# A decoder layer on one core: the opening reordered, matrix 2 partly settled on ScalarE, the turns written out

## Chip, cores and metric

The kernel runs on one core of a Trainium2 chip. The metric is the device time of one execution in microseconds (us). Engines are called by the profile's names: PE (TensorE), DVE (VectorE), ACT (ScalarE), POOL (GpSimd), SP (the engine that issues DMAs). Each runs its own instructions in order; semaphores connect them.

## What is computed

One decoder layer on x (4, 512, 512) with a context (4, 64, 128): a recurrent time-mixing block, a cross attention and a ternary-weight feed-forward block. Cut to what matters here:

```python
def attn(x, ...):                                # "front"
    delta = shift(x) - x
    z = tanh((x + delta * mu_x) @ Wx1).reshape(B, L, 5, 32)
    mr, mw, mk, mv, mg = einsum('blnr,nrd->blnd', z, Wx2)
    r, k, v, g = ((x + delta * m) @ W for m, W in ...)
    decay = exp(-exp(tanh((x + delta * mw) @ Ww1) @ Ww2 + bw))
    # per step: o = r . (S + bonus*k*v);  S = S * decay + k*v
    return (groupnorm(o) * silu(g)) @ Wo

def xattn(q, c, Wq, w_kc_q, w_kc_kv, W_qr, W_kr, Wo):   # "cross"
    # 16 heads; every product of weights alone can be multiplied out ahead
    scores = (q @ Wq.T @ w_kc_q @ W_qr) @ (rope(c) @ W_kr).T
    return softmax(scores) @ rope(c) @ w_kc_kv @ Wo.T

def weight_quant(w):                             # w_gate, w_up, w_down
    s = 1.0 / clip(mean(abs(w)), 1e-5)
    return clip(round(w * s), -1, 1) / s

def ffn(x, w_gate, w_up, w_down):                # "feed"
    h = silu(bitlinear(x, w_gate)) * bitlinear(x, w_up)
    return h_bitlinear(h, w_down)                # Walsh-Hadamard, 8-bit rounding
```

## The kernel before

The tokens are cut into eight chunks of 256 (four sequences, two halves). Chunk n passes through a front (attn) and a back (cross, then feed). The program is a sequence of nine turns. A turn `turn(scan, back, ahead, coming)` holds the second half of the front of chunk `scan` (the scans of its eight units, group norm, output), the back of chunk `back`, the first half of the front of chunk `ahead` (projections), and loads for `coming`. Turn 0 has only `ahead`, turn 1 has `scan` and `ahead` but no back, turns 2 to 7 have all of them, turn 8 ends with `ending`. Turns 2 to 5 are a hardware loop, `with eng.Fori(0, B - 2)`, of two turns, run twice on every engine. Every engine writes its own `turn` with the same calls in an order set by hand.

Turns 0 and 1 also carry work that is done once:

- **fold(pair)**, eight pairs of heads. PE multiplies the weights of a pair with the context: `fold_values` first makes kr, t and m (products of the pair's weights), then, once ACT has copied t and m out of their banks, four value blocks v and qt; `fold_scores` then makes four score blocks g. ACT copies kr, t, m, v and qt out (its `fold`), DVE copies g out (its `fold`), SP's `ship` stores them in two scratch tensors in HBM and loads the next pair's weights. Pairs 0 to 3 are folded in turn 0, pairs 4 to 7 in turn 1.
- **the quantization** of three matrices (8192 float columns on each of 128 partitions, 4 MB): m = 0 (gate), 1 (up), 2 (down). `load_raw` loads one; `magnitudes` (ACT) sums absolute values of 1024 columns per instruction; `weight_total` (PE) and `total` (DVE) make the scale, and raise `wrs_done`; then the columns are scaled and rounded (`scaled_raw`), clamped (`clamped`) and settled into bf16 (`settle`), in pieces. Before, DVE scales matrices 0 and 1, ACT matrix 2; DVE clamps and settles everything. Matrix 1's raw columns lie where the fold buffers were: its tail (columns 4096 to 8191) where the pairs' weights and values were, its head (0 to 4095) in `gv`, where the scores g were.

In turn 0, ACT's order before is `fold(1)`, `f_tanh`, `fold(2)`, `magnitudes(0, range(0, 6))`, `f_tanh_w`, `f_projected k`, `fold(3)`, `magnitudes(0, range(6, 8))`. `magnitudes` waits for the 4 MB of matrix 0.

**Banks.** PSUM has eight banks. `psum_jobs` lists which job uses which bank in which order, and each job waits until the one ahead in its bank has been read. In the front's list before, the reduction of the first four scan units, ("red", 0), shares bank 0 with the second half of the gate projection, ("g", 1), which DVE's `f_gate(p, 1)` must have read; the transposes xT 0 and 1 are in banks 0 and 2.

The names of the steps below: `f_reduce(n, u)` is PE's reduction of scan unit u (profile line L682), `f_bonus` L663, `project`, `k_scores` and other groups of matmuls L499, `mus` L622, `weight_total` L581; on DVE the scan is L1639, the product after it L1657, `f_gate` L1602, `blend` L1586, `scaled_raw` L1489, `clamped` L1493, `settle` L1500, `total` L1472; on ACT `magnitudes` L1063 and `scaled_raw` L1070; on SP `repeat_values` L418, `ship` L388 and L391, `load_raw` L378.

## Time and profile before

| | |
|---|---|
| time, median of 3 runs (lowest, highest) | 1141.09 us (1140.85, 1142.51) |
| the profiled execution's own time | 1141.01 us |
| its span, first to last instruction | 1139.2 us |
| mean granted TensorE clock | 0.971 |
| PE busy | 1039.7 us, 91% of the span |
| DVE busy | 875.1 us, 77% |
| ACT busy | 572.3 us, 50% |
| POOL busy | 313.8 us, 28% |

Busy shares are means over the whole span. The profile also gives them for any stretch, together with the granted clock, and for each instruction (or run of equal ones) its start, its duration, and in square brackets the idle time of the engine ahead of it and what ended that idle time. A clock of 1.00 is 2.4 GHz, 0.50 is 1.2 GHz.

### The profile page before, as it was taken

Reading aid. Unit: us, or ns where it says so; the run is one execution under the profiler, and the core shown is the slowest. Engines: PE = TensorE matmul, PEld = TensorE weight load, DVE = VectorE, ACT = ScalarE, POOL = GpSimd, SP = SyncE. Lnnn points to the kernel's source line nnn. Section 1 sums busy time; section 2 is a strip of 40 time slices with the busy share of each in tenths; the row PEclk is TensorE's granted clock in tenths of the full one; section 3 lists DMA queues with packets and bytes.
Section 4 is the critical chain, followed back from the end, with each engine's and each line's share of the span. In section 5 each row is a group of like instructions: output and inputs, shape, how many; then the busy total and the mean of one; then the engine's idle time right before and its main releaser. Section 6 shows DMA issues by size and latency. Waiting matters only on the chain.

```text
span 1139.2 us, 15420 instructions
## 1 busy us (share of the span) xinstructions
PE 1039.7 (91%) x5078; PEld 623.5 (55%) x5078; DVE 875.1 (77%) x1503; ACT 572.3 (50%) x1262; POOL 313.8 (28%) x212
## 2 busy tenths in 40 slices
PE   6968988598999999899999999999999999989786
PEld 4536546444675456635674467446754567335554
DVE  3339866997889878787798778978898788856694
ACT  3351457435564546354645555455645464457454
POOL 0005322443214420442136121631144204401000
PEclk9989998889999999999999999999999999999898
DMA  8976887352007210432036201620062105322001
GB/s 326 397 282 173 243 295 311 94 140 75 19 20 171 75 70 19 112 113 93 1 70 172 92 2 44 177 95 19 20 172 74 51 19 124 100 74 75 1 1 38
DMA packets 64147, 126.64 MB, mean 111 GB/s; under 512 B 6336, under 2 KB 39360, under 8 KB 60096
## 3 DMA queue, kind: packets, MB, share of 16 engines
q1 hardware_dynamic: 62048, 110.92, 31.9%
q10 hardware_dynamic: 2016, 14.68, 3.8%
q8 instruction: 44, 0.72, 0.3%
q14 instruction: 39, 0.32, 0.1%
HBM read 71.05 MB, written 20.97 MB: 81 GB/s over the span
## 4 chain that ended last, share of the span: by engine, by line
PE 63%; DVE 16%; ACT 7%; issue 6%; DMA 5%; POOL 2%; SPq 1%; DVEq 0%; ACTq 0%; POOLq 0%
PE bank L499 33%; PE bank L807 5%; PE bank L761 4%; PE bank L622 4%; PE bank L840 4%; DVE work L1639 3%; DMA work<-in_ffn 2%; PE bank L682 2%; PE bank L513 2%; PE bank L798 2%; POOL work L2055 1%; DVE work L1768 1%; DVE work L1769 1%; DVE work L1559 1%; PE bank L829 1%
## 5 line engine op out<-in xcount | busy, mean ns | idle before, releaser
L499 PE MATMUL bank<-work,wp 128*128 128x256 f32 (+2 forms) x960 | 222.4, 386 | 4.6 <-DVE work L1559 2.6
L499 PEld LDWEIGHTS bank<-work,wp 128*128 128x128 f32 (+2 forms) x960 | 171.8, 183 | 47.8 <-issue 16.4
L2032 POOL TENSOR_TENSOR work<-work 128x512 f32<-128x512 f32 x64 | 70.5, 1122 | 387.1 <-DVE work L1586 387.1
L2041 POOL TENSOR_TENSOR work<-work 128x1024 f32<-128x1024 f32 x60 | 142.4, 2375 | 99.7 <-DMA work<-work 99.7
L1639 DVE TENSOR_TENSOR_SCAN work<-bank,work 128x256 f32<-128x256 f32 x240 | 161.2, 733 | 9.7 <-POOL work L2041 3.9
L761 PE MATMUL bank<-gv,work 128*128 128x512 f32 x256 | 119.5, 604 | 2.3 <-ACT work L1196 2.1
L499 PE MATMUL bank<-wf,work 128*128 128x512 bf16 x512 | 116.7, 380 | 4.8 <-DVE work L1752 2.2
L499 PE MATMUL bank<-gv,work 128*128 128x512 f32 x256 | 117.2, 602 | 0.2
L1184 ACT ACTIVATE work<-bank,st 128x64 f32<-128x64 f32 x256 | 76.2, 323 | 70.3 <-DVE st L1702 69.9
L499 PEld LDWEIGHTS bank<-wf,work 128*128 128x128 bf16 x512 | 47.8, 98 | 68.5 <-DVE work L1752 5.8
L807 PE MATMUL bank<-wp,work 128*128 128x128 f32 x512 | 71.1, 288 | 12.8 <-ACT work L1229 12.8
L1769 DVE TENSOR_TENSOR work<-work 128x1024 f32<-128x1024 f32 (+1 forms) x80 | 82.1, 1026 | 0.0
L1768 DVE TENSOR_TENSOR work<-work 128x1024 f32<-128x1024 f32 (+1 forms) x80 | 80.7, 1008 | 1.8
L1657 DVE TENSOR_TENSOR work<-work,bank 128x1024 f32<-128x1024 f32 x64 | 78.0, 1219 | 1.7
L499 PEld LDWEIGHTS bank<-gv,work 128*128 128x128 f32 x256 | 46.8, 191 | 55.6 <-issue 55.3
L761 PEld LDWEIGHTS bank<-gv,work 128*128 128x128 f32 x256 | 45.5, 190 | 55.6 <-issue 51.7
L807 PEld LDWEIGHTS bank<-wp,work 128*128 128x128 f32 x512 | 64.9, 199 | 17.1 <-ACT work L1229 14.1
L1778 DVE TENSOR_REDUCE st<-work 128x1 f32<-128x512 f32 x64 | 43.5, 684 | 37.2 <-ACT work L1235 37.0
L1586 DVE TENSOR_TENSOR work<-bank,work 128x512 f32<-128x512 f32 x80 | 51.0, 684 | 22.9 <-PE bank L499 15.6
L622 PE MATMUL bank<-zx,wp 32*128 32x256 f32 x320 | 65.8, 395 | 2.4 <-DVE work L1586 1.5
L499 PE MATMUL bank<-wp,work 128*128 128x512 f32 x128 | 58.9, 613 | 7.0 <-POOL work L2055 7.0
L1220 ACT ACTIVATE work<-bank,st 128x512 f32<-128x512 f32 x64 | 43.1, 685 | 41.5 <-PE bank L499 35.1
(164 smaller groups left out, 1616.5 us busy)
## 6 DMA issues: line engine op xcount, KB each, us to landing
work<-work SPq DMA_DIRECT2D x240, 128.0 KB, 2.4
gv<-g_scratch SPq DMA_DIRECT2D x16, 1024.0 KB, 5.8
gv<-v_scratch ACTq DMA_DIRECT2D x14, 1024.0 KB, 5.1
wf<-in_pairs SPq DMA_DIRECT2D x7, 1792.0 KB, 8.4
v_scratch<-wf SPq DMA_DIRECT2D x64, 128.0 KB, 6.7
g_scratch<-gv SPq DMA_DIRECT2D x8, 1024.0 KB, 8.5
xin<-in_x SPq DMA_DIRECT2D x8, 512.0 KB, 3.9
work<-in_ffn SPq DMA_DIRECT2D x1, 4096.0 KB, 27.3
```

The lines of the kernel that those rows point to most:

```text
L499: last = mm(dst, l, r, start=(n == 0), stop=(n == len(pairs_) - 1), **kw)
L622: last = mm(job.bank[:, C * a:C * a + C], wx2[r:r + RLO, k // 4, (2 * j + a) * P:(2 * j + a) * P + P], zx[r:r + RLO, k, :], start=True, st ...
L761: last = mm(job.bank[:], cross(n).aT[i][:, h, :], gv[:, h // 4, h % 4, :], start=(h == 0), stop=(h == 7))
L807: last = mm(ps[:, a * P:a * P + P], hT[:, j % 2, a * P:a * P + P], had, start=True, stop=True)
L1184: last = f(cross(n).et[i][:, XL * head:XL * head + XL], job.bank[:, XL * h:XL * h + XL], ACT.Exp, bias=mx[:, q, h:h + 1], accum_out=sm[:, ...
L1586: v.tensor_tensor(mix[i % 2][:, 2 * j:2 * j + 2, :], ps[:].rearrange("p (a t) -> p a t", a=2), delta[:, 2 * j:2 * j + 2, 1:C + 1], ALU.mul ...
L1639: last = v.tensor_tensor_scan(S[:, vv, 1:C + 1], decay.bank[:, C * m:C * m + C], vrep(n, u)[:, vv, :], S[:, vv, 0:1], ALU.mult, ALU.add)
L1657: v.tensor_tensor(S[:, :, 0:C], S[:, :, 0:C], r.bank[:, C * m:C * m + C].unsqueeze(1).to_broadcast([P, 4, C]), ALU.mult).then_inc(s["rs_re ...
L1768: v.tensor_tensor(dst[:, g, 0, :], src[:, g, 0, :], src[:, g, 1, :], ALU.add)
L1769: v.tensor_tensor(dst[:, g, 1, :], src[:, g, 0, :], src[:, g, 1, :], ALU.subtract).then_inc(s["bfly"], 1)
L2032: g.tensor_tensor(a, a, xT[:, 2 * j:2 * j + 2, 1:C + 1], ALU.add).then_inc(s["mixed"], 1)
L2041: g.tensor_tensor(kv, kv, kT[:, m, :].unsqueeze(1).to_broadcast([P, 4, C]), ALU.mult).then_inc(s["kv_ready"], 1)
```

## The change

- **Banks**: xT 0 and 1 in banks 2 and 0; ("red", 0) in bank 3 (which `f_gate(p, 0)` frees), "rkb" and ("red", 1) in bank 0.
- **Start**: the rotary tables are a DMA of their own, issued with the context ahead of the first pair's weights; the rest of the constants comes after these. PE waits for the constants only behind `fold(0)`.
- **Turn 0**: `fold_values(2)` goes ahead of `mus(w, k)` on PE, `fold_scores(2)` behind `mus(v)`. ACT does all of matrix 0's magnitudes behind `fold(3)` (three, then `f_decay`, then five). `weight_total(0)` goes behind the v projection. ACT, not DVE, scales matrix 0, in two halves. The kr, t and m of pair 4 (`fold_low(4)`) go to the end of turn 0, on ACT between `f_gate(0)` and `f_gate(1)`.
- **Turn 1**: the rest of pair 4 right behind `f_reduce(0)`, pairs 5 to 7 in parts between the reductions; DVE copies each pair's scores right behind the scan that precedes. SP's `ship` is split likewise, with `repeat_values` of one unit between the parts. The load of matrix 1's tail is issued inside `ship(7)`, ahead of the store of pair 7's scores. Matrix 2 is loaded in whole only once matrix 0 is settled. ACT's magnitudes of matrix 1 are split, `deviation` and `normalised` of the back come later; DVE blends w, k and r before `total(1)`; the last piece of matrix 1 is scaled by ACT.
- **Matrix 2**: pieces in the order 4096, 0, 2176, 6144. Pieces 0 and 1 are clamped and settled by DVE in turn 1, piece 1 between the scans of units 0 and 1. Pieces 2 and 3 are clamped by DVE in turn 2 behind the scans of units 2 and 3, and settled by ACT there, behind the first and the fourth set of exponentials.
- **Loop**: `Fori` is replaced by a Python loop, so all nine turns are written out on every engine.

```diff
-    front = [(0, "xT", 0), (2, "xT", 1), (0, "z"), ...
+    front = [(2, "xT", 0), (0, "xT", 1), (0, "z"), ...
-             (1, "decay"), (3, "rkb"), (0, "red", 0), (3, "red", 1), ...
+             (1, "decay"), (3, "red", 0), (0, "rkb"), (0, "red", 1), ...
...
-            with eng.Fori(0, B - 2) as b:
+            for b in range(B - 2):
...
 # SP
+                if pair == NPAIR - 1:
+                    for w in range(2):
+                        sp.wait_ge(s[f"v_out{w}"], 128 * (NPAIR // 2))
+                    load_raw(1, 4096, 8192, "raw1_tail_in")
...
                     ship(6)
-                    sp.wait_ge(s["wq_done"], SETTLED[0, 0])
-                    load_raw(2, 0, 3072, "raw2_low_in")
                     ship(7)
...
                     load_raw(1, 0, 4096, "raw1_head_in")
                     sp.wait_ge(s["wq_done"], SETTLED[0, 7168])
+                    load_raw(2, 0, 3072, "raw2_low_in")
                     load_raw(2, 3072, 8192, "raw2_high_in")
...
 # ACT
+            def settled_raw(m, j):
+                act.wait_ge(s["quant"], CLAMPS[m, j])
+                lo, hi = RAW[m][j]
+                f(wf[:, m, lo:hi], raw_cols(m, lo, hi), ACT.Identity, bias=unmagic).then_inc(s["wq_done"], 1)
...
-                    act.wait_ge(s["wq_done"], len(SETTLED))
-                    k_exp(k, SCORES[0:2])
+                    k_exp(k, SCORES[0:1])
+                    if settle_now:
+                        settled_raw(2, 2)
+                        act.wait_ge(s["wq_done"], SETTLED[2, 2176])
+                    k_exp(k, SCORES[1:2])
...
-                    magnitudes(0, range(0, 6))
...
                 if fold_now:
                     fold(3)
-                    magnitudes(0, range(6, 8))
+                    magnitudes(0, range(0, 3))
                 if ahead:
                     f_decay(p)
+                if fold_now:
+                    magnitudes(0, range(3, 8))
+                if quantize_now:
+                    magnitudes(1, range(2, 4))
+                    scaled_raw(1, RAW[1][3:4])
+                    magnitudes(2, range(0, 2))
...
 # DVE, turn 1
-                    scale_shift(n, sk, "b", 2, 0)
-                    quantize(1, 0, 2048)
-                    quantize(1, 2048, 4096)
+                    quantize(1, 0)
+                    quantize(1, 1)
...
-                    quantize(1, 6144, 8192)
+                    quantize(1, 2)
+                    stats(number(coming), coming)
                     total(2)
-                    last_quantized(0)
-                    last_quantized(1)
+                    quantize(1, 3)
+                    scale_shift(n, sk, "b", 2, 0)
+                    quantize(2, 0)
...
                     f_gate(p, 0)
+                if quantize_now:
+                    quantize(2, 1)
+                if ahead:
                     f_states(p, *ahead, 1)
                     f_gate(p, 1)
                     f_outputs(p, ahead[1], 1)
-                if quantize_now:
-                    last_quantized(2)
-                    last_quantized(3)
```

PE's order in turn 1, which the diff spreads over many conditions, was reductions 0, f_bonus, 1, fold(4), 2, 3, fold(5), 4, 5, fold(6), 6, 7; it becomes 0, fold_values(4), f_bonus, 1, fold_scores(4), 2, fold_low(5), 3, fold_values(5), 4, fold_scores(5), fold_low(6), 5, fold_values(6), fold_scores(6), 6, fold_low(7), 7.

## Rows read from the trace of the kernel before

**Rows 1.** Busy time by stretch: start:end, length, PE, PEld, DVE, ACT, POOL, clock, DMA share, GB/s.
```profile
0.00:110.70 110.70, 83.33 (x359) 54.49 (x359) 51.83 (x96) 37.48 (x70) 18.73 (x17) 0.94 0.83 298
110.70:166.13 55.43, 50.97 (x289) 28.64 (x289) 46.83 (x76) 26.93 (x49) 20.21 (x11) 0.97 0.83 262
166.13:233.52 67.39, 48.77 (x189) 35.14 (x189) 52.33 (x71) 37.71 (x56) 23.23 (x13) 0.81 0.62 204
...
354.28:474.62 120.34, 117.59 (x590) 70.46 (x589) 100.31 (x180) 62.67 (x143) 38.38 (x26) 1.00 0.28 78
474.62:598.21 123.59, 117.64 (x589) 70.47 (x589) 99.30 (x174) 62.67 (x143) 38.34 (x26) 1.00 0.29 79
```

**Rows 2.** Timeline of PE, turn 0: start, duration, instruction, [idle ahead, releaser].
```profile
39.68 4.29 PE L622 MATMUL bank<-zx,wp 32*128 32x256 f32 x24 [0.85 <-ACT zx L1105]
...
44.91 1.91 PE L528 MATMUL bank<-work,wf 128*128 128x256 f32 x4
...
60.60 1.03 PE L528 MATMUL bank<-work,wf 128*128 128x256 f32 x4
...
74.03 3.72 PE L513 MATMUL bank<-wf 128*128 128x512 f32 x4 [11.12 <-ACT wf L1038]
...
110.70 0.64 PE L682 MATMUL bank<-work,wp 128*32 128x256 f32 x8 [4.39 <-DVE work L1602]
```

**Rows 3.** Timeline of ACT, turn 0.
```profile
65.44 1.06 ACT L1063 ACTIVATE work<-work 128x1024 bf16<-128x1024 f32 x1 [11.92 <-DMA work<-in_ffn]
...
92.95 0.60 ACT L1123 ACTIVATE work<-bank 128x512 f32<-128x512 f32 x1 [2.86 <-PE bank L499]
```

**Rows 4.** Timeline of DVE: the first scan.
```profile
102.03 2.68 DVE L1639 TENSOR_TENSOR_SCAN work<-bank,work,xs 128x256 f32<-128x256 f32 x4
```

**Rows 5.** Timeline of PE, turn 1, from the last reduction to the output.
```profile
147.21 0.64 PE L682 MATMUL bank<-work,wp 128*32 128x256 f32 x8 [1.89 <-DVE work L1657]
...
150.93 1.08 PE L694 MATMUL bank<-work,wp 128*64 128x256 f32 x8 [2.05 <-ACT work L1155]
...
166.13 7.15 PE L499 MATMUL bank<-wp,work 128*128 128x512 f32 x16 [0.52 <-POOL work L2055]
```

**Rows 6.** Timelines of SP and ACT: matrix 1's head and tail.
```profile
171.09 0.35 SPq L378 DMA_DIRECT2D gv<-in_ffn  x1
...
176.45 1.06 ACT L1063 ACTIVATE work<-wf 128x1024 bf16<-128x1024 f32 x1 [6.52 <-DMA wf<-in_ffn]
...
181.35 1.06 ACT L1063 ACTIVATE work<-gv 128x1024 bf16<-128x1024 f32 x1 [0.21 <-DMA gv<-in_ffn]
```

**Rows 7.** Timelines of DVE, ACT and PE, end of turn 1.
```profile
186.62 0.17 DVE L1472 TENSOR_REDUCE st<-bank 128x1 f32<-128x8 f32 x1 [1.48 <-PE bank L581]
...
195.40 1.28 DVE L1586 TENSOR_TENSOR work<-bank,work 128x512 f32<-128x512 f32 x2
...
212.12 4.18 ACT L1070 ACTIVATE work<-work,wp,st 128x2176 f32<-128x2176 f32 x2 [9.87 <-DVE st L1476]
...
220.31 2.68 DVE L1639 TENSOR_TENSOR_SCAN work<-bank,work 128x256 f32<-128x256 f32 x4
...
229.04 1.08 PE L682 MATMUL bank<-work,wp 128*32 128x256 f32 x8 [13.65 <-DVE work L1602]
...
229.95 3.29 DVE L1493 TENSOR_SCALAR work<-work 128x1920 f32<-128x1920 f32 x1
```

**Rows 8.** Groups of equal instructions by form: count, busy us, mean ns.
```profile
L1489 DVE TENSOR_SCALAR wf<-wf,st 128x2048 f32<-128x2048 f32 x2 | 3.5, 1741 | 0.0
...
L1493 DVE TENSOR_SCALAR work<-work 128x2048 f32<-128x2048 f32 x2 | 2.4, 1219 | 0.0
```

**Rows 9.** Timelines of PE and DVE in turns 3 and 4.
```profile
387.52 0.69 DVE L1674 TENSOR_TENSOR work<-work,bank 128x512 f32<-128x512 f32 x1 [0.77 <-PE bank L682]
...
389.13 1.04 PE L595 MATMUL bank<-wp,work 128*128 128x128 f32 x8
...
478.23 1.09 PE L725 MATMUL bank<-wp,work 128*128 128x128 f32 x8 [2.98 <-issue]
```

More of the change, by code:

```diff
@@ L537, in fold_values, with values @@
                 last.then_inc(job.full, 1)
+            def fold_values(pair):
+                u = pair % 2
+                wox = part(u, "wo").rearrange("p (h n) -> p h n", h=2)
+                wq = part(u, "wq").rearrange("p (h n) -> p h n", h=2)
+                def values(h, bp):
+                    job = pair_use(pair, f"v{h}{bp}")
+                    pe.wait_ge(job.freed, job.before)
+                    mm(job.bank[:], vlow[u][:, C * h + bp * P:C * h + bp * P + P], wox[:, h, :], start=True, stop=True
+                       ).then_inc(job.full, 1)
                 pe.wait_ge(*pair_read(pair, "t"))
@@ L572, in fold @@
             def fold(pair):
+                fold_low(pair)
                 fold_values(pair)
@@ L917, in turn @@
                 if quantize_now:
-                    fold(6)
+                    fold_values(6)
+                    fold_scores(6)
                 if cross_now:
@@ L1023, in fold, with fold_low @@
             def fold(pair):
-                q, u = pair // 2, pair % 2
-                def values(a):
-                    job = pair_use(pair, f"v{a // 2}{a % 2}")
-                    act.wait_ge(job.full, job.before + 1)
-                    if a == 0 and q > 0:
-                        act.wait_ge(s[f"v_out{u}"], 128 * q)
-                    f(vst[u][:, a, :], job.bank[:], ACT.Copy).then_inc(job.freed, 1)
+                fold_low(pair)
+                fold_values(pair)
+            def fold_low(pair):
+                u = pair % 2
                 job = pair_use(pair, "kr")
@@ L1041, in fold, with fold_values, values @@
                 f(mp[u], job.bank[:, 0:2 * XR], ACT.Copy).then_inc(job.freed, 1)
+            def fold_values(pair):
+                q, u = pair // 2, pair % 2
+                def values(a):
+                    job = pair_use(pair, f"v{a // 2}{a % 2}")
+                    act.wait_ge(job.full, job.before + 1)
+                    if a == 0 and q > 0:
+                        act.wait_ge(s[f"v_out{u}"], 128 * q)
+                    f(vst[u][:, a, :], job.bank[:], ACT.Copy).then_inc(job.freed, 1)
                 values(0)
@@ L1319, in turn @@
                     deviation(p, sf, "f", 1, 0)
-                    for pair in range(4, 7):
-                        fold(pair)
+                    fold(5)
+                    fold(6)
+                    fold_low(7)
                 if fold_now:
```

215 lines of the change are left out of this document (132 added, 83 removed).

## Prediction

> **What bounds the kernel now.** I read the busy time by stretch first. From turn 3 on PE works 117.6 of 120.3 us at full clock [rows 1]: these turns are PE's, and nothing done once matters there. The idle time lies in turns 0 and 1: to 110.70 us PE has 27.4 idle of 110.7, then 4.5 of 55.4, then 18.6 of 67.4, the last stretch at a clock of 0.81 [rows 1]. That is some 50 us, and the change works there. The timeline of PE says who holds it. In turn 0: 11.12 us for ACT's copy of pair 3's products, and 4.39 for DVE's `f_gate(1)` ahead of the first reduction [rows 2]. In turn 1: 1.89, 2.05 and 0.52 [rows 5], and at its end 13.65, again for `f_gate(1)` [rows 7]. One more gap is outside the opening: 2.98 us, released by nothing but issue, at the first k_turn of turn 4, where the hardware loop jumps back [rows 9]; that turn takes 123.59 where its neighbour takes 120.34 [rows 1].
>
> The sum goes by position: how much earlier each milestone comes.
>
> **Turn 0.** ACT stands in `magnitudes(0, 0..5)` behind the load of matrix 0 (first sum at 65.44 after 11.92 of idle, [rows 3]), and pair 3's m lies behind them. The new order puts fold(3) first: the 11.12 us go, and with them half of the 3.72 us that the next four matmuls took at half rate, 1.9 [rows 2]. The 0.85 us that `mus` waits for tanh is covered by fold_low(2) and fold_values(2), work that was there anyway, and the slow run at 44.91 (1.91 against 1.03 for the same four matmuls at 60.60) should go too, 0.9 [rows 2]. Together 14.7. Bounds: 12.0 if the last two stay, 15.5 if the rest of that slow stretch is full rate. The scaling of matrix 0 and its magnitudes now lie on ACT between the v projection and `f_gate(0)`. The first sum can start at 65.4 as before; fold(3)'s copies end about 66; eight sums of 1.18 and the decay's 0.9 end at 76.4, the v projection at 77.7, so `weight_total(0)` waits for nothing. ACT's scaling goes by two pieces, 4224 columns in 4.18 us (0.99 ns per column, [rows 7]), so 4.1 per half of 4096: ready at 82.5, DVE's clamp at 85, the first scan at 102.0 − 14.7 = 87.3 [rows 4]. Cover 2.4 us; gone, each us lands on the scan.
>
> The Trainium skill, ScalarE: Activation LUTs, "Rules for kernel authors", speaks against this edit: it sends adds and multiplications to VectorE. Its rule would have the 8192 columns cost more on ACT. The trace agrees on the direction: 0.99 ns per column on ACT [rows 7] against 0.85 on DVE for 2048 in 1741 ns [rows 8]. By its rule alone the edit is a loss of about 1.1 us of engine time; it is the free time of ACT that decides, and it is a rival below.
>
> fold_low(4) comes to PE behind the gate projection (2.7 us), the same work that left turn 1. On ACT it stands ahead of `f_gate(1)`, whose tanh waits for it: DVE's gate comes about 0.8 us later than its shift. In front of SP's `repeat_values` ship(3) now puts 4 MB of traffic behind matrix 0: 0 to 1 us. I take 14.2 for DVE's chain. The new bank of ("red", 0) lets the first reduction go after `f_gate(0)`, and pair 4's values lie behind it: the 4.39 of PE is filled [rows 2].
>
> The earlier context at the very start gives kr and t a start of some 1 us sooner, but m waits for the second part of pair 0's weights, behind the same bytes: nothing.
>
> **Turn 1 to f_out.** From the first scan (102.03) to the last reduction (147.21) DVE sets the pace: 45.2 us [rows 4, 5]. The new order alternates scans and copies of g; by my walk DVE waits about 3 us for `fold_scores` 4, 5 and 6, and loses the 2.2 us that it waits now for unit 6's values: 1 to 3 us longer, I take 2. Last reduction at 135.0. From there to f_out it is 18.9 us [rows 5]; fold_low(7), 2.7, now lies ahead of it and 1.8 of the 2.05 wait goes (fold(6)'s copies no longer stand before `f_sums(1)`): 14.4 to 15.1. f_out at 149.8 against 166.13: 16.3 earlier. Bounds 13 and 18.
>
> **f_out to turn 2.** Now `total(1)` comes at 187.1, right behind matrix 1's head, which landed at 181.3 (issued 171.09; the tail landed 4.9 earlier) [rows 6, 7]. From `total(1)` DVE works almost without a pause, 33.7 us, to the scan at 220.31 [rows 7]: DVE is the bound here, and the change takes from it. First the start: pair 7's values are stored by about 143.5, tail issued 146.5, landed 153.5; pair 7's scores queue behind it, head issued 155.5, landed 162.5 (2 MB take 4.9 by the distance of the two landings, and 2 to start). PE from f_out: 7.1 f_out, 3.9 `mus` w, k and v, 5.5 projections of w and k, 1.0 decay, and some 1.1 of waits for blends: 168.4; ACT then copies the decay 0.9, sums two pieces 2.4, and total follows 0.9 later: 172.6. If PE falls to half clock here as it does in the third stretch [rows 1], 4 us more; that is the upper bound, 177; the lower, 171. So `total(1)` is 14.5 earlier.
>
> From there DVE's chain loses blend r, 1.3 [rows 7]; one scaling, 1.7 [rows 8]; the second piece of matrix 2 (clamp and settle, 2.4 at 1.2 each, [rows 8]); and most of the 2.3 that it waits for ACT's scaling, since ACT scales while DVE is in matrix 1's last piece; and it gains 0.3 (`scale_shift`). A settle of 2048 columns beside a POOL product takes up to 2.1 more than alone, by the clamp of 229.95, 3.29 for 1920 columns where 2048 took 1.22 [rows 7, 8]: now it is paid once or twice, then too. 33.7 − 7.4 = 26.3; taken step by step in the new order it comes to 22.0 to 24.1, because of further waits of the old chain (the two blends' and `stats`' starts). I take 24.3, between. Then `f_gate(0)` is 5.1 after the scan's start, the moved piece 2.6 to 3.3, scan 1 and `f_gate(1)` 3.5: `f_gate(1)` ends at 172.6 + 24.3 + 11.6 = 208.5. f_reduce(0) and k_turn go before that, thanks to the new bank; f_bonus follows, 1.0 (1.9 at half clock), and the first k_scores at 210.0 against 233.52 [rows 1]: 23.5 earlier. ACT in the same time needs 2.1 + 9.4 + 1.8 + 1.6 us ahead of scaled piece (2, 0), 14.9 in all against DVE's 16.5 to `total(2)`: cover 1.6.
>
> **Turn 2.** DVE clamps two pieces without settling them, 2.4; ACT settles them, 1.9 each (0.99 ns per column), the first while it waits for the next maximum, the second ahead of the copy of at(0, 1), which PE waits for: 1. The values' load comes 1 later. Nothing else in the turn is new: it gives back 0 to 3, I take 1.5. Steady turns: the transposes' second half now waits for `f_sums(1)`, done at 388.2, and starts at 389.7 [rows 9]: covered by 1.4.
>
> **Loop.** Written out, the gap of 2.98 goes; the turn's excess is 3.25 [rows 1, 9]. I take 3.2, bounds 0 and 3.5.
>
> **Sum.** 23.5 − 1.5 + 3.2 = 25.2. Span 1139.2 − 25.2 = 1114.0; with the 1.8 outside it 1115.8 us. The profiled execution (1141.01) is within 0.1 of the median of the runs. Own range of this case: legs at their better ends 1109.5, at their worse 1121.
>
> **Rivals.**
> *ACT becomes the bound at the two ends* (the skill's rule as a mechanism): matrix 0's scaling ends after 85, or (2, 0)'s after DVE is ready, so the scan follows ACT. For it: covers of 2.4 and 1.6 only. Against: ACT is busy 37.7 of 67.4 there [rows 1]. Price 3 to 9, time 1121 to 1126.
> *The loads decide*: the head, behind pair 7's scores, behind the tail, lands 5 or more later than 162.5; cover to ACT's need (167) 4.5. For it: the DMA engines are busy 0.83 in the stretch ahead [rows 1]. Every us beyond goes on the path: 1121 to 1127.
> *More than forecast*: PE at full clock through turn 1 and the DVE chain at 22: 1104 to 1110.
> *Writing the loop out does nothing*: the 2.98 comes back elsewhere as instruction fetch; 1119.
> *Slower, by the banks*: in each of seven fronts xT's second half waits for `f_sums(1)`. Cover 1.4; to lose 25 us DVE's sum must be 5 us later in every turn, which is where it decides. DVE has 20 us of idle per turn against that [rows 1]. Price from there 1 us per turn and us: above 1141, say 1145.
>
> **Chances.** Forecast's case 0.50, ACT 0.14, loads 0.12, more 0.12, loop 0.05 (faster in all, 0.93). Banks 0.03; the rest, some collision that eats all, 0.04, three quarters of it no change. About 0.2% is what this kernel's runs can tell from no change. The range 1106 to 1126 takes in the first five cases but for their tails.
>
> **What would show it.** Right: no idle of 11 us near 63; the first reduction near 93 to 95; f_out near 150; `total(1)` near 173; the first k_scores near 210; all turns from 3 on at 120.3. Wrong: new gaps of PE ahead of reductions 3 to 6 above 5 us together; DVE waiting for ACT's scaling; ACT idle before matrix 1's sums; a steady turn above 121.

## The result, and the profile after

The changed kernel takes 1133.44 us in the median of 7 runs (1127.73 to 1135.06) against 1141.99 for the kernel before (7 runs): a ratio of 0.9898, 95% interval 0.9878 to 0.9918. It is faster, by 8.6 us between these medians and 11.6 by the ratio, where 25.2 was forecast: 1115.8 would have been a ratio of 0.978. The changed kernel ran twice more beside the experiments below and gave 0.9889 and 0.9873 (14.2 and 14.3 us between medians), with profiled executions of 1128.65 and 1131.32 us. The first one profiled, shown here, took 1135.06 (span 1133.3), the longest of its seven; where it differs from the other two, the text says so.

Busy time by stretch of the changed kernel, cut at the same milestones as [rows 1]: to the first reduction, to the last, to f_out, to the first k_scores of turn 2, then two turns.

```profile
0.00:93.22 93.22, 82.07 (x377) 55.48 (x377) 41.42 (x89) 45.48 (x74) 17.84 (x17) 0.96 0.95 352
93.22:140.30 47.08, 38.38 (x199) 19.41 (x199) 38.77 (x65) 16.79 (x30) 15.48 (x7) 0.89 0.84 257
140.30:157.43 17.13, 16.63 (x72) 8.39 (x73) 11.59 (x17) 9.76 (x18) 5.99 (x4) 0.82 0.38 88
157.43:227.51 70.08, 50.75 (x188) 36.38 (x189) 52.19 (x71) 39.49 (x57) 23.52 (x13) 0.79 0.62 208
...
350.48:470.57 120.09, 117.13 (x585) 70.47 (x588) 99.67 (x179) 62.72 (x143) 38.41 (x26) 1.00 0.28 80
```

The first reduction is 17.5 us earlier than in [rows 1], f_out 8.7, the first k_scores of turn 2 (227.51 against 233.52) only 6.0. So turn 0 gave what was forecast (the first reduction was expected near 93 to 95), and turn 1 gave two thirds of it back. (The other two profiles have the first k_scores at 224.28 and 227.03.) Steady turns stay at 120.1.

PE of the changed kernel, the lines that answer to [rows 2, 5, 7], with the slow group behind the first wait:

```profile
93.22 0.64 PE L702 MATMUL bank<-work,wp 128*32 128x256 f32 x8 [1.12 <-DVE work L1680]
...
108.38 0.64 PE L702 MATMUL bank<-work,wp 128*32 128x256 f32 x8 [2.84 <-DVE work L1735]
108.94 3.68 PE L554 MATMUL bank<-wf 128*128 128x512 f32 x4
...
123.81 1.08 PE L702 MATMUL bank<-work,wp 128*32 128x256 f32 x8 [2.84 <-DVE work L1735]
...
140.30 1.08 PE L702 MATMUL bank<-work,wp 128*32 128x256 f32 x8 [3.01 <-DVE work L1735]
...
216.18 1.08 PE L702 MATMUL bank<-work,wp 128*32 128x256 f32 x8 [9.16 <-DVE work L1680]
...
225.67 2.05 PE L683 MATMUL bank<-work,wp 128*128 128x256 f32 x4 [6.51 <-DVE work L1680]
227.51 4.11 PE L515 MATMUL bank<-gv,work 128*128 128x512 f32 x8
```

The 11.12 us of [rows 2] are gone. In their place stand three waits of 2.84, 2.84 and 3.01 us for DVE's product ahead of reductions in turn 1, 8.7 together. At the end of turn 1 the 13.65 of [rows 7] have become 9.16 and 6.51.

DVE of the changed kernel in turn 1: the first scan, and its only waits between scans.

```profile
87.93 2.68 DVE L1717 TENSOR_TENSOR_SCAN work<-bank,work,xs 128x256 f32<-128x256 f32 x4 [3.83 <-POOL xs L2127]
...
117.21 2.48 DVE L1518 COPY gv<-bank 128x512 f32<-128x512 f32 x4 [2.11 <-PE bank L586]
...
133.11 2.49 DVE L1518 COPY gv<-bank 128x512 f32<-128x512 f32 x4 [5.15 <-PE bank L586]
```

The two engines stand in turn, each for the other: PE's products of g (L586) are queued behind the reduction that needs DVE's last product, so PE is idle while DVE scans, and DVE is idle ahead of the copy of g while PE makes up for it. The same copy in the second profile of the changed kernel, where PE's clock was higher (0.96 from the first reduction to the last, against 0.89 here):

```profile
131.43 2.48 DVE L1518 COPY gv<-bank 128x512 f32<-128x512 f32 x4 [2.42 <-PE bank L586]
```

PE's three waits are the same there (2.84, 2.84, 3.01), but DVE's are 2.06 and 2.42 and not 2.11 and 5.15.

Loads of matrix 1, on SP and ACT, the lines that answer to [rows 6]: the tail (wf), the store of g of pair 7, the head (gv), and ACT's first sum of each.

```profile
154.85 0.35 SPq L379 DMA_DIRECT2D wf<-in_ffn  x1
157.44 0.37 SPq L403 DMA_DIRECT2D g_scratch<-gv  x1
166.20 0.35 SPq L379 DMA_DIRECT2D gv<-in_ffn  x1
...
163.60 1.06 ACT L1107 ACTIVATE work<-wf 128x1024 bf16<-128x1024 f32 x1 [4.82 <-DMA wf<-in_ffn]
...
174.85 1.06 ACT L1107 ACTIVATE work<-gv 128x1024 bf16<-128x1024 f32 x1 [3.85 <-DMA gv<-in_ffn]
```

End of turn 1 on DVE (`total(1)`, two settlings, the first scan, the moved piece, the second scan):

```profile
182.15 0.17 DVE L1543 TENSOR_REDUCE st<-bank 128x1 f32<-128x8 f32 x1
...
198.01 3.42 DVE L1571 TENSOR_SCALAR wf<-wf 128x2048 bf16<-128x2048 f32 x1
...
204.85 3.27 DVE L1571 TENSOR_SCALAR wf<-wf 128x2048 bf16<-128x2048 f32 x1
...
210.96 2.67 DVE L1717 TENSOR_TENSOR_SCAN work<-bank,work 128x256 f32<-128x256 f32 x4
...
216.05 2.69 DVE L1564 TENSOR_SCALAR work<-work 128x2176 f32<-128x2176 f32 x1
218.77 3.33 DVE L1571 TENSOR_SCALAR wf<-work 128x2176 bf16<-128x2176 f32 x1
```

and on POOL at the same time (L2127 are the products that the coming scans need):

```profile
198.00 2.35 POOL L2127 TENSOR_TENSOR work<-work 128x1024 f32<-128x1024 f32 x1 [1.10 <-DMA work<-work]
204.33 2.71 POOL L2127 TENSOR_TENSOR work<-work 128x1024 f32<-128x1024 f32 x1 [3.98 <-DMA work<-work]
215.22 2.37 POOL L2127 TENSOR_TENSOR work<-work 128x1024 f32<-128x1024 f32 x1 [8.19 <-DMA work<-work]
217.82 6.49 POOL L2127 TENSOR_TENSOR work<-work 128x1024 f32<-128x1024 f32 x2 [0.22 <-DMA work<-work]
```

Each long clamp or settling ends about 1.1 us behind a product: 204.33 + 2.71 = 207.04, and the settling of 204.85 ends at 208.12; 215.22 + 2.37 = 217.59, and the clamp of 216.05 ends at 218.74. Alone, such an instruction takes 1.23. The kernel before had one long settling ahead of the scan too, beside a product of POOL from 207.21 to 210.54:

```profile
208.36 3.26 DVE L1500 TENSOR_SCALAR wf<-wf 128x2048 bf16<-128x2048 f32 x1
```

### The profile page after: what moved, and what is told of

It reads as the page before. It is cut to its first block, busy times and chain, and to the rows that moved or that the text cites. A ratio compares the mean times of both kernels' runs of the same rounds, so it can differ in the third digit from the quotient of the medians.

```text
span 1133.3 us, 14439 instructions
## 1 busy us (share of the span) xinstructions
PE 1045.7 (92%) x5048; PEld 627.0 (55%) x5078; DVE 865.2 (76%) x1499; ACT 585.8 (52%) x1267; POOL 314.8 (28%) x212
## 4 chain that ended last, share of the span: by engine, by line
PE 70%; DVE 16%; ACT 6%; DMA 3%; issue 3%; POOL 2%; SPq 0%; DVEq 0%; ACTq 0%; POOLq 0%
PE bank L515 36%; PE bank L827 6%; PE bank L781 5%; PE bank L642 5%; PE bank L860 4%; DVE work L1717 4%; PE bank L554 3%; PE bank L702 3%; DVE work L1735 2%; PE bank L818 2%; POOL work L2141 2%; DVE work L1846 1%; DVE work L1847 1%; DVE wf L1571 1%; DVE work L1637 1%
## 5 line engine op out<-in xcount | busy, mean ns | idle before, releaser
L515 PEld LDWEIGHTS bank<-work,wp 128*128 128x128 f32 (+2 forms) x960 | 173.0, 184 | 47.9 <-issue 11.5
L2127 POOL TENSOR_TENSOR work<-work 128x1024 f32<-128x1024 f32 x60 | 145.0, 2417 | 115.5 <-DMA work<-work 115.5
L781 PE MATMUL bank<-gv,work 128*128 128x512 f32 x256 | 122.5, 617 | 4.2 <-ACT work L1246 4.2
L515 PE MATMUL bank<-wf,work 128*128 128x512 bf16 x496 | 113.3, 379 | 6.4 <-DVE work L1830 2.2
L515 PE MATMUL bank<-gv,work 128*128 128x512 f32 x256 | 117.2, 602 | 0.0
L827 PEld LDWEIGHTS bank<-wp,work 128*128 128x128 f32 x512 | 65.5, 200 | 16.8 <-ACT work L1279 16.3
```

Source lines behind the costliest of these rows:

```text
L515: last = mm(dst, l, r, start=(n == 0), stop=(n == len(pairs_) - 1), **kw)
L781: last = mm(job.bank[:], cross(n).aT[i][:, h, :], gv[:, h // 4, h % 4, :], start=(h == 0), stop=(h == 7))
L827: last = mm(ps[:, a * P:a * P + P], hT[:, j % 2, a * P:a * P + P], had, start=True, stop=True)
L2127: g.tensor_tensor(kv, kv, kT[:, m, :].unsqueeze(1).to_broadcast([P, 4, C]), ALU.mult).then_inc(s["kv_ready"], 1)
```

## The experiments

Four batches, each beside runs of the kernel before on the same chip. A difference in us between two kernels is taken inside a batch where both are in it, and otherwise by the ratios.

**The loop alone.** The kernel before with only this edit:

```diff
-            with eng.Fori(0, B - 2) as b:
+            for b in range(B - 2):
```

> The kernel before, with nothing changed but the loop over turns 2 to 5 written out. Theory (the gap of 2.98 us is the jump's own): turn 4 takes 120.3 instead of 123.6, the time falls by 3.2 us (2.8 to 3.6), ratio 0.997. Rival (the gap comes back as fetches elsewhere): the steady turns grow by as much in sum, the time moves by less than 1 us.

Measured: 1140.49 against 1142.67, ratio 0.9977 (0.9955 to 0.9999), so 2.6 us with an interval from 0 to 5: the time alone would hardly tell it, the profile does. The 2.98 us ahead of turn 4's k_turn are gone, and turns 4 and 5 follow at 120.1 and 120.2. In the changed kernel the lead over the kernel before grows across turn 4 from 4.05 us (470.57 against 474.62) to 7.4 (590.78 against 598.21): 3.4.

**Pair 3 ahead of matrix 0's sums, undone.** The changed kernel with ACT's sums back where they were in turn 0:

```diff
                     fold(2)
+                    magnitudes(0, range(0, 6))
...
                     fold(3)
-                    magnitudes(0, range(0, 3))
...
-                    magnitudes(0, range(3, 8))
+                    magnitudes(0, range(6, 8))
```

> The changed kernel, with ACT's first six sums of matrix 0 in turn 0 back between the copies of pair 2 and those of pair 3, as in the kernel before; the banks, the pieces of pair 4, the scalings on ACT and all of turn 1 stay as changed. It sizes what that one move is worth. Theory A (the forecast's step for turn 0): PE waits 8 to 12 us near 63 us again, the first reduction of turn 1 comes 8 to 12 us later than 93.2 and the kernel is slower than the changed one by as much less 1 to 3 us, about 1140 to 1144, so at or above the kernel before. Theory B (the gain of turn 0 is mostly eaten later whatever its size, since turn 1 waits for loads and clock): the first reduction comes 8 us or more later, but the first k_scores of turn 2 only 2 to 5 us later, and the time is 1135 to 1139.

Measured: 1143.69 against 1142.50 (10 and 13 runs), ratio 1.0014 (0.9996 to 1.0033). The whole gain is gone. PE waits again, and the first reduction comes at 105.76, 11.5 to 12.5 us later than in the three profiles of the changed kernel:

```profile
71.26 3.54 PE L554 MATMUL bank<-wf 128*128 128x512 f32 x4 [10.28 <-ACT wf L1071]
```

So this one move is worth as much as the whole change, and everything else in it, the 2.6 us of the loop included, comes to about nothing without it.

**Pairs folded whole in turn 1.** The changed kernel with `fold(4)` to `fold(7)` of turn 1 in one piece each and in their old places on PE, ACT, DVE and SP (turn 0's `fold_low(4)` stays). On PE:

```diff
-                if quantize_now:
-                    fold_low(5)
                 if scan:
                     f_reduce(n, range(3, 4))
                 if quantize_now:
-                    fold_values(5)
+                    fold(5)
```

> The changed kernel, with pairs 4 to 7 folded whole in turn 1, where they stood in the kernel before (only kr, t, m of pair 4 stay at the end of turn 0). Theory (the parts between the reductions cost what turn 1 lost: DVE waits for scores that PE makes only after its own wait for DVE): last reduction at 133 instead of 140.3, the output of turn 1 at 151 instead of 157.4, the time 4 to 7 us below the changed kernel's. Rival (turn 1 is late because of the clock alone, whatever the order): the last reduction stays at 138 or later and the time within 2 us.

> The changed kernel with the pairs folded whole in turn 1, as run once before (0.9838 of the kernel before, with the changed kernel at 0.9898 in other runs), beside the changed kernel on the same chip. If the pieces cost what the first run showed, it is 4 to 8 us faster than the changed kernel beside it; if the two runs were chance, within 2 us.

Measured: 0.9838 (0.9789 to 0.9888), and again 0.9827 (0.9803 to 0.9851), where the changed kernel beside it had 0.9873: 1125.07 against 1130.23, 5.2 us faster. The last reduction comes at 133.45 and 132.38, and DVE never waits for PE between its scans (its one wait there is 0.79 for POOL, in the second run). Folding in pieces costs about 5 us in the time. Not all of it is the waits. Two to four us of what is gained at the last reduction go again up to f_out (20.6 and 18.9 us, against 16.3 to 17.1), and some 2 come behind `total(1)`: in both profiles the settling of piece (1, 4096) met no product of POOL and took 1.23, and from `total(1)` to the first scan it is 26.3 and 26.7, against 28.7 to 28.9.

**PE kept busy in the waits.** The changed kernel with five matmuls of 512 columns, whose result nothing reads, ahead of the reductions of units 3, 5 and 7:

```diff
                     fold_low(5)
+                    filler(5, 5)
                 if scan:
                     f_reduce(n, range(3, 4))
```

> The changed kernel with five matmuls of 512 columns more on PE ahead of reductions 3, 5 and 7 of turn 1, written into a bank that the next value block overwrites; no result changes. They fill the waits of 2.8 to 3.0 us. Theory (half of the loss is the half clock that follows each wait): the groups of values behind reductions 3, 5 and 7 take 1.98 for four instead of 3.7, the output of turn 1 comes 3 to 6 us earlier, the time falls by 2 to 5. Rival (DVE's chain alone decides): the groups are faster, but the last reduction and the time move by less than 1.

Measured: 0.9885 (0.9842 to 0.9927) in 5 runs: no difference from the changed kernel, though with an interval of this width one of 2 us could not be told. The values' matmuls behind each such reduction take 1.98 us, not 3.68, yet the last reduction stays at 139.82. That does not clear the clock, since the filling is longer than the waits of 2.84 to 3.01 that it was to fill:

```profile
120.34 4.51 PE L579 MATMUL bank<-wp 128*128 128x512 f32 x10
124.79 0.64 PE L708 MATMUL bank<-work,wp 128*32 128x256 f32 x8
```

By the 3.99 us that lie between a scan's start and its reduction where PE waits, DVE's products were ready 1.3 to 1.4 us before each of these three reductions. The second profile of the changed kernel tells more: with the same waits on PE and a clock of 0.96, from first scan to last reduction it is 49.6 us and not 52.4. From the reduction of unit 5 to that of unit 6, PE takes 7.33 us there (124.86 to 132.19) and 10.06 in the first profile (123.81 to 133.87), and DVE's wait in this stretch is shorter by the same 2.73. So the waits come from the order, and the half clock makes them up to 2.8 us dearer. The profile of the filled kernel is the fastest of its five (1124.48, median 1129.35). Its granted clock is 1.00 from the first reduction to `total(1)`, and there the last reduction to f_out takes 14.73 us and f_out to `total(1)` 22.5.

**Only DVE's copies later.** PE, ACT and SP keep the pieces; DVE copies g of pairs 5 and 6 one scan later:

```diff
-                if quantize_now:
-                    fold(5)
...
                     f_scan(n, b, h, range(5, 6))
+                if quantize_now:
+                    fold(5)
```

> The changed kernel, with only DVE's copies of g of pairs 5 and 6 one place later in turn 1 (behind the sixth scan, and behind the last); PE, ACT and SP keep the folds in pieces. In the changed kernel DVE stood 2.11 and 5.15 us ahead of these copies, its only waits between the scans, and the last reduction came at 140.30; with the folds whole on all engines it came at 133.45, 6.9 us sooner. Theory A (a copy of g put ahead of the scan that feeds the reduction which PE has queued ahead of the products of g): DVE has no wait ahead of a scan, the last reduction comes at 133 to 136, the turn 4 to 7 us sooner, and the kernel is 4 to 7 us faster than the changed one. Theory B (the pieces on PE themselves, with a wait ahead of each third reduction): DVE's waits go but PE's waits stay, the last reduction comes at 138 or later and the time is within 2 us of the changed kernel.

Measured: median 1125.61 but from 1121.41 to 1134.29 in 6 runs, ratio 0.9823 (0.9791 to 0.9855); the changed kernel beside it 0.9889. Its profiled execution is the longest of the six, and there the last reduction comes at 141.64: waits have moved to PE, which now needs the bank that DVE has not copied, and one scan of DVE waits 3.10 for POOL.

```profile
122.12 0.67 PE L530 MATMUL bank<-work,wf 128*128 128x256 f32 x2 [1.98 <-DVE gv L1518]
...
136.35 1.19 PE L530 MATMUL bank<-work,wf 128*128 128x256 f32 x2 [3.41 <-DVE gv L1518]
```

The first expectation (last reduction at 133 to 136) missed. The median suggests a gain of some 3 us (1128.98 for the changed kernel beside it), the profile, of the slowest execution, doesn't show one. So it stays open how much of the 5 us is DVE's place for its copies and how much PE's order; what the profile shows is that with PE's pieces as they are and the copies later, PE waits for DVE at two new places.

**The loads and ACT's copy of k.** First, the tail's load back behind the store of g; second, ACT's copy of k and the decay ahead of the head's sums; third, both.

```diff
-                if pair == NPAIR - 1:
-                    for w in range(2):
-                        sp.wait_ge(s[f"v_out{w}"], 128 * (NPAIR // 2))
-                    load_raw(1, 4096, 8192, "raw1_tail_in")
...
                     ship(7)
+                    for u in range(2):
+                        sp.wait_ge(s[f"v_out{u}"], 128 * (NPAIR // 2))
+                    load_raw(1, 4096, 8192, "raw1_tail_in")
```

> The changed kernel, with the load of matrix 1's tail issued behind the store of g of the last pair again, as in the kernel before, and not ahead of it. In the changed kernel the store was issued at 157.44 us, 2.6 behind the tail, and the head could not be issued until 166.20; its sums began at 174.85. Theory A (the loads decide the total): the store goes out near 155, the tail behind it near 155 to 157, the head is issued near 158 to 160, and its sums start 3 to 6 us sooner (169 to 172), total(1) at 177 to 179, the turn's end and the kernel 2 to 4 us faster than the changed kernel (about 1130). Theory B (the loads move but the total is set by other work, the copy of k and the products of r on PE ahead of weight_total): head 3 us or more earlier, total(1) by less than 1.5, and the time within 1.5 us of the changed kernel. Theory C: the tail comes so much later that the tail's sums (163.60) and with them all ACT's work move later, and nothing is won.

```diff
-                if quantize_now:
-                    magnitudes(1, range(0, 2))
                 if ahead:
                     f_projected(p, "k", kT)
...
-                    magnitudes(1, range(2, 4))
+                    magnitudes(1, range(0, 4))
```

> The changed kernel, with ACT's copy of k and the two exponentials of the decay ahead of the first two sums of matrix 1's head in turn 1. Theory A (the queue on ACT holds PE): PE's wait of 2.62 us before the products of mus r at 177.71 goes down to about 0.6, these products don't run at half clock (3.77 for x8 comes down to 2), PE's work up to weight_total(1) is 3 us earlier, total(1) keeps its time because it waits for ACT's sums as well (180.6) or comes 1 us sooner, v and r's products are some 3 us sooner, and the kernel is 0 to 3 us faster than the changed one. Theory B (ACT bound): the sums of the head start 1.5 us later, total(1) and all behind it is 1 to 1.5 later, and the kernel is as much slower.

> The changed kernel with both edits of the two kernels that moved the load of matrix 1's tail behind the last store of g, and ACT's copy of k ahead of the head's sums. Alone, the first had the head issued 3 us sooner (163.22) and total(1) at 181.30, 0.8 behind PE's products; the second had the products of mus r early, and total(1) at 182.30 behind ACT's sums, 3.6 behind PE. Theory A (each stands behind the other): together total(1) comes at 178 to 180, 2 to 4 us earlier than in the changed kernel, counted from f_out 20.5 to 22, and the kernel is 3 to 6 us faster than the changed one. Theory B (the head's landing alone decides): total(1) is as in the first of the two, 181 or later, and the time within 1 us of it.

Measured: 0.9877 (0.9840 to 0.9914), 0.9885 (0.9852 to 0.9917), 0.9902 (0.9874 to 0.9931): none can be told from the changed kernel by 4 runs each. From f_out to `total(1)` it is 24.7, 24.0 and 24.2 us in the three profiles of the changed kernel, and 23.2, 23.9 and 23.9 in these. With the store first, the head is issued at 163.22 and not 166.20, but the tail goes out 3.8 later and the two overlap: the head's first sum starts at 174.94, as before (174.85). With the copy of k first, PE stands 3.59 ahead of `weight_total(1)` for ACT's sums. My expectation of 3 to 6 us for the pair missed: the bytes and ACT's sums stand right behind each other. In the profile with the store first the settling of piece (1, 4096) met no product (196.01, 1.23 us), and `total(1)` to the first scan took 26.3 and not 28.7 to 28.9: which instructions meet depends on when `total(1)` falls.

**The moved piece behind the second scan.**

```diff
-                if quantize_now:
-                    quantize(2, 1)
                 if ahead:
                     f_states(p, *ahead, 1)
...
                     f_outputs(p, ahead[1], 1)
+                if quantize_now:
+                    quantize(2, 1)
```

> The changed kernel, with DVE's clamp and settling of piece (2,1) behind the second scan's output of turn 1 and not between the first and the second. In the changed kernel they took 2.69 and 3.33 us beside POOL's products, and PE waited 6.51 us for f_gate(1), with the first k_scores at 227.51. Theory A (the moved piece costs the turn's end): f_gate(1) ends 4 to 6 us sooner, the first k_scores near 222 to 224, and the kernel is 2 to 5 us faster than the changed one. Theory B (the work only changes place: scan 2 of turn 2 starts at the same time, since DVE is the bound across the turn's edge): first k_scores is 4 us sooner, but the scores wait later for the settled matrix or for DVE's scans, the last f_out of turn 2 within 1 us of 276.1, and the time the same.

Measured: 0.9885 (0.9853 to 0.9917), no difference that these runs can tell. PE's wait for `f_gate(1)` is down to 0.54, but the first k_scores (224.68) waits 5.60 for ACT's copy of the turned chunk, which waits for just this piece to be settled.

**ACT's settling of the last piece later in turn 2.**

```diff
                     k_exp(k, SCORES[3:4])
-                    if settle_now:
-                        settled_raw(2, 3)
-                        act.wait_ge(s["wq_done"], SETTLED[2, 6144])
                     k_attn_turned(k, 0, 1)
                     k_attn_turned(k, 1, 0)
+                    if settle_now:
+                        settled_raw(2, 3)
+                        act.wait_ge(s["wq_done"], SETTLED[2, 6144])
```

> The changed kernel with ACT's settling of matrix 2's last piece moved from ahead of the two copies of turned attention weights to behind them, in turn 2. Theory: PE's wait of 2.71 us there and the half clock behind it (6.72 for eight matmuls that take 3.70) go, turn 2 is 4 to 5.5 us shorter and so is the time. Rival (turn 2 is held by DVE's scans, so the wait moves to the next reduction): the gap goes, but the time falls by less than 1.5.

Measured: 0.9896 (0.9852 to 0.9941). PE's wait of 2.71 us for the turned attention (253.15 in the changed kernel) is down to 0.63, and a new one of 2.52 for DVE's product stands at 258.36. From turn 2's first reduction to its f_out it is 57.5 us, against 60.0, 58.5 and 58.4 in the three profiles of the changed kernel: 1 us, too little for these runs.

**POOL's products out of DVE's way.** The changed kernel with three waits on POOL: the product of unit 0 until piece (1, 2) is settled, of unit 1 until (2, 0), of unit 2 until (2, 1).

```diff
+                if n == 1:
+                    gp.wait_ge(s["wq_done"], SETTLED[2, 4096])
+                    f_products(n, range(1, 2))
+                    gp.wait_ge(s["wq_done"], SETTLED[2, 0])
+                    f_products(n, range(2, 5))
-                if scan:
+                elif scan:
                     f_products(n, range(1, 5))
...
                     add_x(p, "g")
+                    if p == 1:
+                        gp.wait_ge(s["wq_done"], SETTLED[1, 4096])
                     f_products(p, range(0, 1))
```

> The changed kernel, with POOL's products for the scans held back at three places so that they no longer run beside DVE's clamps and settlings: the first until the piece (1,2) is settled, the second until (2,0), the third until (2,1). In the two profiles of the changed kernel a clamp or settling of 2048 that meets a product of POOL ends 1.1 us behind that product's end (194.93 to 198.19 beside a product from 194.33 to 197.10; 201.61 to 204.88 beside 201.33 to 203.79; 215.55 to 218.87 beside the next) and takes 3.26 to 3.32 us in place of 1.23. Theory A (DVE waits until POOL's instruction is through, and its work is what bounds total(1) to the first k_scores): the settlings take 1.23 to 1.3 each, total(1) to the first scan takes 24 to 25.5 us in place of 28.9, the wait for f_gate(1) shrinks from 6.5 to 3 to 5 us, the first k_scores comes 5 to 8 us sooner and the kernel is 4 to 7 us faster than the changed one. Theory B (the products are as much on the path: scan 0 or scan 2 then waits for its product): the settlings are short, but DVE waits 2 to 4 us for POOL, and the time is within 2 us of the changed kernel.

> The changed kernel as it is, to stand beside the other three on this chip: 0.987 to 0.992 of the kernel before.

Measured: 1124.11 against 1130.23 for the changed kernel beside it (6 runs each; ratios 0.9831, 0.9804 to 0.9858, and 0.9873, 0.9849 to 0.9897): 6.1 us faster, for three added waits. DVE with the products held:

```profile
177.68 0.17 DVE L1543 TENSOR_REDUCE st<-bank 128x1 f32<-128x8 f32 x1 [0.96 <-PE bank L601]
...
193.69 1.23 DVE L1571 TENSOR_SCALAR wf<-wf 128x2048 bf16<-128x2048 f32 x1
...
199.40 1.23 DVE L1571 TENSOR_SCALAR wf<-wf 128x2048 bf16<-128x2048 f32 x1
...
203.47 2.67 DVE L1717 TENSOR_TENSOR_SCAN work<-bank,work 128x256 f32<-128x256 f32 x4
208.56 1.28 DVE L1564 TENSOR_SCALAR work<-work 128x2176 f32<-128x2176 f32 x1
209.88 1.29 DVE L1571 TENSOR_SCALAR wf<-work 128x2176 bf16<-128x2176 f32 x1
```

The same four instructions took 3.42, 3.27, 2.69 and 3.33. From `total(1)` to the first scan it is 25.8 us where the changed kernel has 28.8; PE's waits at the end fall from 9.16 and 6.51 to 5.91 and 3.07, and from `total(1)` to the first k_scores (216.58) it is 38.9 against 45.4.

**Together.** First all five of the loads, k, whole folds, piece and settling; then whole folds, later settling and held products.

> The changed kernel with the pairs folded whole in turn 1, the tail's load behind the last store of g, ACT's copy of k ahead of the head's sums, piece (2,1) behind the second scan, and ACT's settling of the last piece behind the two copies of turned attention in turn 2; turn 0's order and the loop written out stay. If what each mends is its own loss, the gains add: 7 or 8 from the folds, 2 to 4 from store and k, 1 to 2 from the piece, 2 from the settling, so 12 to 16 us below the changed kernel, about 1115 to 1119, which is the forecast for the change itself. If they hide one another (DVE is the bound over the whole of turn 1, and each frees only the same microseconds), it is no better than the whole folds alone, within 2 us of 8 below the changed kernel.

> The changed kernel as it is, run with the others to stand beside them: 0.987 to 0.992 of the kernel before. Its profile tells whether the long settlings on DVE (3.42 and 3.27 us at 198 and 205 us) and the waits of 2.84, 2.84 and 3.01 us of PE ahead of the reductions are there again, or are chance of one execution.

> The changed kernel with three edits: pairs folded whole in turn 1, ACT's settling of the last piece behind the two copies of turned attention, and POOL's products held as in the kernel beside it. If the losses are separate: 4 to 7 from the folds, 1 to 3 from the settling, 4 to 7 from the products, so about 10 to 15 us below the changed kernel, near 1117, with the first k_scores of turn 2 at 212 to 216 (the forecast for the change was 210.0 and 1115.8). If they hide one another, no better than the whole folds, 3 to 8 below.

Measured: 0.9847 (0.9814 to 0.9879) for the five, against 0.9889 for the changed kernel: 2.2 us by the medians, no more than the folds alone. For the three, 1120.48 in 6 runs against 1130.23: ratio 0.9792 (0.9766 to 0.9819), 9.7 us faster than the changed kernel and 24.1 faster than the kernel before. It is the fastest kernel here, and nearly what was forecast for the change itself (0.978).

## Why the prediction was too low

The steps that failed are two terms of the sum: the 1 to 3 us for scans and copies of g in turn, and the price of DVE's instructions beside POOL's products, from `total(1)` to the first k_scores. Two smaller terms, both between the last reduction and `total(1)`, missed the same way.

**Turn 0: right.** On PE it gave more, on DVE a little less: the gate projection ends at 89.5 against 106.3 (16.8 earlier), and the first scan, which was to come 14.2 to 14.7 earlier, starts at 87.93, 89.02 and 88.71 in the three profiles (14.1, 13.0 and 13.3 earlier). The move of pair 3 was priced at 11.1 + 1.9 us; to undo it costs 11.5 to 12.5 at the first reduction. One step has another reason than given: DVE waited 1.12 us for ACT's scaling, for which I had seen 2.4 of cover, but it did not matter, since the scan then waited 3.83 for POOL's product; before, that scan had no wait [rows 4]. And the price of the scaling that went to ACT was read from the wrong row: 0.85 ns per column is the mean of instructions that stood beside POOL, while the 8192 columns themselves took DVE 5.21 us in the kernel before (0.64 ns per column) and take ACT 7.48 (0.91). The engine time lost is 2.3 us, not 1.1; it cost nothing that shows, as ACT was free.

**Turn 1's pace: the term that failed first.** I took 2 us longer (1 to 3) for scans and copies of g in turn. From first scan to last reduction the profiles have 52.4, 49.6 and 52.1 us (87.93 to 140.30, 89.02 to 138.62, 88.71 to 140.81), not 45.2 + 2 = 47.2: the last reduction comes at 140.30, 138.62 and 140.81 where 135.0 was forecast. The sum had DVE wait about 3 us for `fold_scores`; it waits 7.3, 4.5 and 6.9, because PE has them behind a reduction that DVE feeds, and most where PE's clock was lowest. A third copy of g, 2.5 us, also lies ahead of the last reduction now, and before it lay behind. With the folds whole the stretch is 42.5 and 43.2 us, and the time 5.2 less, about 2 of which belong behind `total(1)`. What I named beforehand as a sign of being wrong, gaps of PE above 5 us together ahead of the reductions, is there with 8.7.

**Last reduction to f_out: too short by 1.5 to 2.3.** Forecast 14.8, measured 17.1, 16.3 and 16.8; PE works almost throughout, at a clock of 0.82 to 0.89; in the filled kernel's one profile, at 1.00, it is 14.73, as forecast. So this term left out that PE would run part of it at the lower clock. f_out at 149.8 became 154.9 to 157.6.

**f_out to `total(1)`: the load rival, in part.** Forecast 22.8, measured 24.0 to 24.7. The head was to land at 162.5 and was there at 174.8: 8.3 us of it because the tail was issued later, then 1.75 for the tail's landing (8.75 us, not 7.0), 0.6 to the head's issue, 1.65 for its landing. I had ACT's sums wait for nothing; it stood 4.82 and 3.85 us. Undoing the order of store and load won at most 1.5 us of this stretch and nothing that the times show, nor did copying k first, so what is left of this term (1.2 to 1.9 us) is the loads' bytes and ACT's sums together, with the clock (0.90 to 0.98); which of them isn't separated by these runs. In the filled kernel's one profile, at a clock of 1.00 and with the head's first sum 7.4 us behind its issue and not 8.6, it is 22.5, as forecast.

**`total(1)` to the first scan, and the moved piece: the terms that failed most.** Forecast 24.3 within bounds of 22 and 26.3; measured 28.8, 28.9 and 28.7. I had the mechanism's row, the clamp of 3.29 beside a POOL product [rows 7], but I read it as a price to be paid "once or twice, then too". The kernel before paid it once before the scan (the settling of 208.36). Now it is paid at two settlings before the scan (2.0 to 2.2 each) and at the clamp and the settling of the moved piece: 6.0 us together, where I had 2.6 to 3.3. From the scan's start to the first k_scores I had 13.1, and it is 16.6. Holding the products gives 6.1 us back in the time and 6.5 between the two milestones.

Over the three profiles: 3.6 to 5.8 us lost up to the last reduction, 1.5 to 2.3 to f_out, 1.2 to 1.9 to `total(1)`, 4.4 to 4.6 to the scan and 3.5 behind it. That is 14.3 to 17.5, the amount by which the first k_scores (224.28 to 227.51) misses 210.0.

**Turn 2 and the loop: right.** Turn 2 gave back 2.2 us in the first profile and 0.6 in the other two (forecast 1.5); the loop gave 3.4 in the profile (forecast 3.2). The banks cost nothing: steady turns are 120.1, and the rival of a slower kernel has no sign. ACT as the bound at the two ends did not come about as I described it: DVE never waited for the scaling of piece (2, 0), and ACT stood 4.34 us for `total(2)`.

The range, 1106 to 1126, was too narrow because I let one rival in at a time, while all terms of the likeliest case between the first scan and the first k_scores missed in the same direction. Its figures for them were taken from queues walked one engine at a time and, up to `total(1)`, at full clock.

## What to carry to other kernels

Undo the one move that you believe in: here a single reordering on ACT, work that waits for a load put behind work that others wait for, was worth the whole change, and the rest cancelled out. When work is cut into pieces between steps of a chain that goes from engine to engine, walk both queues together: a piece that a consumer takes early is only early if its producer isn't queued behind the consumer's own next result. Before a gap is called harmless or guilty by filling it, see that the filling isn't longer than the gap: 4.51 us in waits of 2.84 to 3.01 moved the reductions themselves. And where DVE's plain clamps and conversions meet POOL's products, hold back the one that isn't needed yet; three added waits on semaphores were worth 6 us.

## What the runs showed of the hardware

A clamp or settling of 2048 float columns on DVE takes 1.23 us alone, and beside a product of POOL it lasts until 1.1 us behind that product's end (2.69 to 3.42 in four places of the profile, 1.23 to 1.29 in the same places once the products were held). It goes both ways: the product of 204.33 takes 2.71 and not 2.35, where a clamp of DVE runs until 204.82, and the two from 217.82 take 6.49 together. The scans and the copies out of a bank beside POOL's products keep their 2.67 and 2.48. The Trainium skill, SBUF — State Buffer, "Who interferes with whom", counts `tensor_scalar` among the DVE instructions that can contend with GpSimd (POOL) in their two-port modes: there is a shared pair of ports, whichever starts first has it for its whole instruction, and the other waits it out. By that rule the DVE instruction would end its own length behind the product, 1.23 us or, for 2176 columns, 1.28; in the three places where the product has a row of its own it ends 1.08, 1.08 and 1.15 behind, so the trace agrees to 0.15 us.

Two waits of 2.84 us on PE were followed by 3.68 and 3.78 us for a group of values' matmuls in one profiled execution (clock 0.89 in the stretch), and by 3.27 and 1.98 in another of the same kernel with the same waits (clock 0.96); 1.98 is the time at 1.00. So the clock varies between executions. It goes with 2.8 us of difference in the pace of turn 1 (52.4 and 49.6), and over the whole execution it goes with the time: of the seven runs of the changed kernel the three fastest (1127.7 to 1129.2) had a mean clock of 0.970 to 0.971, and the four slowest (1133.4 to 1135.1) of 0.961 to 0.967.
